# A recurrent mixer with a gated feed-forward block: chunk 0's two half runs replaced by a longer prelude and one run of the whole width

**Trace summary.** How to read it: one execution, slowest core, us unless ns; L and a number is a source line. 1 busy time by engine, 2 the same in 40 slices (tenths; PEclk the granted TensorE clock), 3 DMA queues, 4 the chain that set the end, 5 groups by cost and what they waited for, 6 DMA issues and landing times.

```text
span 1157.6 us, 13993 instructions
## 1 busy us (share of the span) xinstructions
PE 1082.1 (93%) x5366; PEld 554.7 (48%) x5450; DVE 622.5 (54%) x860; ACT 326.6 (28%) x405; POOL 307.0 (27%) x207
## 2 busy tenths in 40 slices
PE   5788768769999999999999999999999999999998
PEld 2367647544444444444444444444444444444443
DVE  6668437554654674475565484376466475341112
ACT  4375153215131423124222413133311503110000
POOL 0222102421352133411252124412162135311111
PEclk9799889889999999999999999999999999999999
DMA  8833200300110001100110001100110000000000
GB/s 332 292 121 126 83 1 2 109 1 37 37 55 19 5 33 37 73 2 37 37 73 1 37 1 37 73 2 37 37 73 1 37 1 1 1 1 37 1 1 36
DMA packets 19484, 55.62 MB, mean 48 GB/s; under 512 B 1504, under 2 KB 10848, under 8 KB 15712
## 3 DMA queue, kind: packets, MB, share of 16 engines
q1 hardware_dynamic: 19424, 54.73, 13.1%
HBM read 42.14 MB, written 12.58 MB: 47 GB/s over the span
## 4 chain that ended last, share of the span: by engine, by line
PE 78%; DVE 1%; issue 1%; POOL 0%; ACT 0%; DVEq 0%; POOLq 0%
PE po L448 9%; PE pg L440 9%; PE pl L440 9%; PE pg L438 9%; PE po L446 9%; PE pl L438 8%; PE pg L439 8%; PE po L447 8%; PE pl L439 8%; PE pst L375 1%; PE pst L418 0%; PE pst L413 0%; DVE xn L783 0%; DVE eb L777 0%; POOL psum L930 0%
## 5 line engine op out<-in xcount | busy, mean ns | idle before, releaser
L947 POOL TENSOR_TENSOR work<-work 128x512 bf16<-128x512 f32 (+1 forms) x144 | 203.8, 1416 | 695.0 <-DVE work L797 683.9
L790 DVE TENSOR_TENSOR work<-work,pl 128x512 f32<-128x512 f32 (+1 forms) x144 | 90.0, 625 | 441.3 <-PE pl L440 416.8
L573 ACT ACTIVATE work<-pg 128x512 f32<-128x512 f32 (+1 forms) x144 | 79.2, 550 | 657.4 <-PE pg L440 657.1
L438 PE MATMUL pg<-xn,w1h 128*128 128x512 f16 (+1 forms) x576 | 207.8, 361 | 22.9 <-issue 9.9
L440 PE MATMUL pg<-xn,w1l 128*128 128x512 f16 (+1 forms) x576 | 207.7, 361 | 1.6 <-issue 0.2
L440 PE MATMUL pl<-xn,w3l 128*128 128x512 f16 (+1 forms) x576 | 206.7, 359 | 1.4
L438 PE MATMUL pl<-xn,w3h 128*128 128x512 f16 (+1 forms) x576 | 206.9, 359 | 0.0
L448 PE MATMUL po<-work,w 128*128 128x512 f16 (+1 forms) x568 | 203.5, 358 | 1.5
L446 PE MATMUL po<-work,w 128*128 128x512 f16 (+1 forms) x568 | 203.7, 359 | 1.1 <-POOL work L947 1.1
L439 PE MATMUL pg<-xn,w1h 128*128 128x512 bf16 (+1 forms) x548 | 196.8, 359 | 0.0
L439 PE MATMUL pl<-xn,w3h 128*128 128x512 bf16 (+1 forms) x549 | 196.7, 358 | 0.0
(11 more groups left out here) (127 smaller groups left out, 966.6 us busy)
## 6 DMA issues: line engine op xcount, KB each, us to landing
v<-ctx_t SPq DMA_DIRECT2D x7, 1024.0 KB, 5.7
bv<-x_tok SPq DMA_DIRECT2D x7, 1024.0 KB, 4.8
xin<-x_t SPq DMA_DIRECT2D x7, 1024.0 KB, 7.0
out_t<-x SPq DMA_DIRECT2D x7, 1024.0 KB, 3.9
x<-w_t SPq DMA_DIRECT2D x6, 512.0 KB, 3.8
xn<-w_t SPq DMA_DIRECT2D x6, 512.0 KB, 3.5
w_turn<-work SPq DMA_DIRECT2D x2, 1024.0 KB, 5.6
bv<-x_tok SPq DMA_DIRECT2D x2, 512.0 KB, 4.2
```

What stands on the lines that cost most here:

```text
L438: pe.matmul(bank[:, 0:run.n], hi, nh, start=(k == 0), stop=False)
L573: act.activation(sg[:, j % 2, 0:run.n], pg[:, 0:run.n], ACT.Silu).then_inc(gated, 1)
L790: dve.tensor_tensor(hf[:, j % 2, run.cols], sg[:, j % 2, 0:run.n], pl[:, j % 2, 0:run.n], ALU.mult).then_inc(hidden, 1)
L947: pool.tensor_tensor(hl[:, j % HBUF, run.cols], hf[:, j % 2, run.cols], hh[:, j % HBUF, run.cols], ALU.subtract).then_inc(hid_lo, 1)
```

**Timings so far.**

| quantity | value |
| --- | --- |
| time, median of 3 | 1160.04 us (1158.57 to 1160.68) |
| time of the profiled execution | 1160.38 us |
| span in its trace | 1157.6 us |
| TensorE busy (PE) | 1082.1 us, 93% |
| VectorE (DVE), ScalarE (ACT), GpSimd (POOL) busy | 622.5, 326.6, 307.0 us |
| mean granted TensorE clock | 0.977 |
| TensorE's share of the chain that ended last | 78% |

**Reference program.**

```python
x = x + tanh(g_xattn[0]) * wkv(time_decay, time_first, layernorm(x), ctx)   # per channel, step by step over 256 tokens
# wkv: y_t = (aa + exp(u + k_t) v_t) / (bb + exp(u + k_t)), then aa, bb decay by exp(-exp(time_decay)) and take in exp(k_t) v_t, exp(k_t)
xn = layernorm(x)
hidden = fwht(silu(xn @ W1.T) * (xn @ W3.T))                                # 2048 wide, Walsh-Hadamard transform / sqrt(2048)
x = x + tanh(g_ffn[0]) * (hidden @ W2.T)
```

**Modification.** There are no half runs. The prelude does the fronts of both batches of chunk 0, and batch 0's up products of slots 0 to 3 (256 columns wide) are done in the prelude too, between the last eight tiles of W2. One run follows for chunk 0: its slots 0 to 3 do the up products of batch 1 alone, its slots 4 to 15 those of both batches at 512 columns, and all 16 down products are 512 wide; chunk 1's front lies within this run. The second norm of chunk 0 is made in token order: x1 is transposed, its moments are taken by VectorE's statistics, ScalarE normalises it, and it is transposed back. The low part of a tile of W2 is now the tile's bank less its high part by a TensorE product with minus the identity, copied out by ScalarE (`tile_lo`), where VectorE subtracted before; W2's tiles take three banks instead of four. There is one exponential per channel group instead of two, and the current token's weight is a per-channel factor in VectorE's operation after the scan (`with_token`). The order of the loads changes with these.

```diff
...
+            def cols(self, j):
+                if self.half and j < AHEAD:
+                    return slice(self.r * T, self.r * T + T)
+                return slice(0, TOK)
+
+            def n(self, j):
+                return T if self.half and j < AHEAD else TOK
 
...
+            def turn_x1(b):
+
+                pe.wait_ge(x1_done, b + 1)
+                if b == 0:
+                    wait_mixed(pe, TILES)
...
+            def turn_xn(b):
+
+                pe.wait_ge(x1_normed, JB * b + JB)
+                for m in range(2):
+                    for i in range(2):
+                        for n in range(JB):
+                            k, col = 2 * m + i, i * T + n * P
+                            mm = pe.transpose(turn_banks[m][:, col:col + P],
+                                              block_of(xt, b * JB + n)[:, k * P:(k + 1) * P], ident)
+                    mm.then_inc(xn_turned, 1)
...
             def mix_slots(i):
                 pe.wait_ge(turned[i // KT], 16)
-                if i < KT:
-                    wait_mixed(pe, TILES - KT + i + 1)
-                wait(pe, w2_lo, i - KT + 1)
-                pe.matmul(po[:, i % KT, :], across, tile_rows(i), start=True, stop=True).then_inc(blk_mm, 1)
+                if i < W2_BANKS:
+                    wait_mixed(pe, TILES)
+                wait(pe, w2_lo, i - W2_BANKS + 1)
+                pe.matmul(po[:, i % W2_BANKS, :], across, tile_rows(i), start=True, stop=False,
+                          skip_group_check=True).then_inc(blk_mm, 1)
+
+            def less_hi(i):
+
+                pe.wait_ge(w2_clamped, i + 1)
+                if i == 0:
+                    pe.wait_ge(minus_set, 1)
+                pe.matmul(tile_bank(i), minus[:, :], tile_home(w2h, i), start=False, stop=True,
+                          skip_group_check=True).then_inc(neg_mm, 1)
...
                         down_product(run, j - LAG)
                     elif not run.half:
                         down_product(run.previous(), SLOTS - LAG + j)
                     front_at(run, j, 2, front)
 
-            a = Run(0)
+            a, b = Run(0), Run(1)
             pe.wait_ge(ones_set, 1)
             pe.wait_ge(mats_loaded, 16)
             for i in range(2):
                 mix_rows(i)
             for m in range(2):
                 transposes(a, m)
-            for i in range(2, TILES):
+            for i in range(2, 8):
                 mix_rows(i)
-            for i in range(4):
+            for m in range(2):
+                transposes(b, m)
+            for i in range(8, TILES):
+                mix_rows(i)
+            for i in range(3):
                 mix_slots(i)
-            mean_half(a)
-            for i in range(4, 6):
+            turn_x1(0)
+            for i in range(3, 5):
+                less_hi(i - 3)
                 mix_slots(i)
-            var_by_token(a)
-            for i in range(6, 8):
+            turn_xn(0)
+            for i in range(5, 8):
+                less_hi(i - 3)
                 mix_slots(i)
-            spread_factors(a)
-            for i in range(8, TILES - LATE_TILES):
-                mix_slots(i)
-            ffn(a)
-            ffn(Run(1))
+            pe.wait_ge(xn_hi, 2)
+            pe.wait_ge(xn_lo, 2)
+            for j in range(LATE_PAIRS):
+                if j < AHEAD:
+                    ups(a, j)
+                    up(a, j, w3h, w3l, pl[:, j % 2, :], hidden, 2, lin)
+                for i in range(8 + 2 * j, 10 + 2 * j):
+                    less_hi(i - 3)
+                    mix_slots(i)
+            turn_x1(1)
+            for i in range(TILES - 3, TILES):
+                less_hi(i)
+            turn_xn(1)
+            ffn(b)
...
+            def tile_lo(i):
+                act.wait_ge(neg_mm, i + 1)
+                act.copy(tile_home(w2l, i), tile_bank(i)).then_inc(w2_lo, 1)
...
             tok_normalise(a)
-            act.wait_ge(biases, 2)
+            act.wait_ge(biases, 1)
             for m in range(2):
                 exps(a, m)
-            for i in range(ON_VECTOR, TILES):
+            act.wait_ge(limited, 1)
+            act.activation(weight, tfc, ACT.Exp).then_inc(cst_weight, 1)
+            tok_normalise(b)
+            for i in range(4, 7):
+                keep_rows(i)
+            for m in range(2):
+                exps(b, m)
+            for i in range(7, 9):
                 keep_rows(i)
             logs(a)
             inverses(a)
-            unit_hi(0)
-            unit_hi(1)
-            for i in range(4):
+            for i in range(9, TILES):
+                keep_rows(i)
+            for n in range(2):
+                unit_hi(n)
+            for i in range(3):
                 tile_hi(i)
-            squares(a)
-            for i in range(4, 8):
-                tile_hi(i)
-            norm_hi(a)
-            for i in range(8, TILES - LATE_TILES):
-                tile_hi(i)
-            ffn(a)
-            ffn(Run(1))
+            logs(b)
+            inverses(b)
+            tile_lo(0)
+            x1_normalise(0)
+            tile_hi(3)
+            tile_lo(1)
+            turned_hi(0)
+            tile_hi(4)
+            for n in range(2, 4):
+                unit_hi(n)
+            for i in range(2, 5):
+                tile_lo(i)
+                tile_hi(i + 3)
+            act.wait_ge(put[0], 16)
+            for j in range(LATE_PAIRS):
+                if j < AHEAD:
+                    silu(a, j)
+                for i in range(5 + 2 * j, 7 + 2 * j):
+                    tile_lo(i)
+                    tile_hi(i + 3)
+                if j in (2, 3):
+                    unit_hi(j + 2)
+            x1_normalise(1)
+            for i in range(TILES - 3, TILES):
+                tile_lo(i)
+            turned_hi(1)
+            ffn(b)
...
+            dve.tensor_scalar(bias, bias, SHIFT, None, ALU.add).then_inc(biases, 1)
             dve.wait_ge(cst_tanh, 1)
             dve.tensor_scalar(gt[:, 2:3], gt[:, 2:3], -1.0, None, ALU.mult).then_inc(gains, 1)
             dve.tensor_scalar(gt[:, 3:4], gt[:, 3:4], float(np.sqrt(0.5)), None, ALU.mult).then_inc(gains, 1)
+            dve.wait_ge(mats_loaded, 16)
+            dve.tensor_scalar(minus[:, :], ident, -1.0, None, ALU.mult).then_inc(minus_set, 1)
             dve.wait_ge(cst_decay, 1)
-            dve.wait_ge(pads_set, 3)
-            dve.tensor_copy(decays[:, :, 1:ROW], decay.unsqueeze(2).to_broadcast([P, KT, T])).then_inc(rows_decay, 1)
-            for i in range(2, ON_VECTOR):
+            dve.wait_ge(pads_set, 1)
+            dve.tensor_copy(decays[:, :, 2:ROW],
+                            decay.unsqueeze(2).to_broadcast([P, KT, T - 1])).then_inc(rows_decay, 1)
+            tok_moments_of(b)
+            for i in ON_VECTOR:
                 keep_rows(i)
             weigh(a)
-            scan(a, ea, scan_b)
-            scan(a, v, scan_a)
-            add_states(a)
-            unit_lo(0)
+            scan(a, ea, eb, scan_b)
+            with_token(a, ea, eb, scan_b, den_done)
+            scan(a, v, bv, scan_a)
+            with_token(a, v, bv, scan_a, num_done)
+            weigh(b)
             over(a)
             residual(a)
-            for i in range(2):
-                tile_lo(i)
-            centre(a)
-            for i in range(2, 4):
-                tile_lo(i)
-            rsqrt(a)
+            scan(b, ea, eb, scan_b)
+            with_token(b, ea, eb, scan_b, den_done)
+            x1_moments_of(0)
+            unit_lo(0)
             unit_lo(1)
-            normalise(a)
-            for i in range(4, 6):
-                tile_lo(i)
-            norm_lo(a)
-            for i in range(6, TILES - LATE_TILES):
-                tile_lo(i)
-            ffn(a)
-            ffn(Run(1))
+            turned_lo(0)
+            scan(b, v, bv, scan_a)
+            dve.wait_ge(put[0], 16)
+            dve.wait_ge(put[1], 16)
+            times_lin(a, 0)
+            hidden_hi(a, 0)
+            with_token(b, v, bv, scan_a, num_done)
+            unit_lo(2)
+            times_lin(a, 1)
+            hidden_hi(a, 1)
+            unit_lo(3)
+            over(b)
+            residual(b)
+            times_lin(a, 2)
+            hidden_hi(a, 2)
+            unit_lo(4)
+            times_lin(a, 3)
...
```

More of the change, by code:

```diff
@@ L26 @@
 HBUF = 4
+AHEAD = 4
 EPS = 1e-5
@@ L374, in transposes @@
                         col = i * T + n * P
-                        mm = pe.transpose(bank[:, col:col + P], xt[:, blk, k * P:(k + 1) * P], ident)
+                        mm = pe.transpose(bank[:, col:col + P], block_of(xt, blk)[:, k * P:(k + 1) * P], ident)
                 mm.then_inc(transposed, 1)
[L378 to L390, removed]
-                    for j in range(JB):
-                        for k in range(KT):
-                            mm = pe.matmul(pst[:, j:j + 1], batch_rows(ea, run.r)[:, k, j * P:(j + 1) * P],
-                                           ones[:, 0:1], start=(k == 0), stop=(k == KT - 1))
-                else:
```

(160 more changed lines are left out.)

443 lines of the change are left out of this document (207 added, 236 removed).

**Predicted.** After the first 256 us TensorE was taken as the bound. A 119 us whole-width run starting at 100 us puts the next run at 219 instead of 256: 37 us less than 1160, so 1123 us, range 1107 to 1141.

**After the run.** New time over old: 0.9742, so faster.

The changed kernel takes 1130.14 us (median) against 1159.51 us of the kernel before: a ratio of 0.9742, 95% interval 0.9723 to 0.9761, 29.4 us less. Its profiled execution took 1130.67 us, with a span of 1128.8 us against 1157.6. Of its four executions one was slow at 6499.8 us, which is not explained; the other three took 1128.78 to 1130.67 us, and the ratio rests on these.

A forecast was written before the change was run, and what follows sets the result against it.

The forecast's parts named there:

- this idle time: Half runs' second part, 150 to 256 us: TensorE busy only 74.27 of 106 us, at a granted clock of 0.90.
- The whole-width run: Chunk 0's single run: 10.6 us and 100 us of matmuls plus 8 us, 119 us from its start to the next.
- 8 us of allowance: Whole-width run: transposes and sums of the next front, late inputs and a clock not yet full may add 8 us.
- 9.4 us of low parts on ScalarE: Prelude: sixteen W2 low parts at 587 ns each put 9.4 us on ScalarE, while 10.5 us leave VectorE.
- batch 1's front of some 25 us: Prelude: batch 1's front comes in, two scans of 2.4 us and the rest of its chain, some 25 us.
- The exchange that the prediction feared: Rival: W2's tiles, one after another through three banks, drag the prelude to 145 us; time near 1168; slower 0.03.
- the sum: Whole-width run starts at 100 us and takes 119; next run starts at 219 us instead of 256, 37 us less.
- The serial chain of transposes, moments, normalising and casts: Prelude's end: this chain ends it, though batch 0's up-slots overlap a part of batch 1's front; no size of its own.
- The four up-slots: Prelude: batch 0's four up-slots, 10.6 us, overlap a part of batch 1's incoming front.
- The start of the half runs: Kernel before: half runs begin at about 62 us, where TensorE fills with matmuls, and last about 194 us to 256.
- the prelude's growth: Prelude: the whole-width run was put to start at 100 us, where the first half run began at 62.

**Why the prediction was right.**

The main cause of the measured 29.4 us is that TensorE no longer stands waiting for chunk 0's fronts: its two half runs, 197.5 us long, became one run of 123.4 us, while the prelude grew by only 44.2 us; from chunk 1 on next to nothing moved (901.8 and 902.9 us). In the half runs TensorE was idle for 47.2 of the 194 us from 62 to 256 us, in the new run for 8.5 of 123.5 us. The prediction read this idle time from the rows and built on it (74.27 us busy of 106); what TensorE waited for it did not say.

A part of that idle time was tried from the other side: the kernel before, with the fronts of batch 1 and chunk 1 cut from 256 to 16 tokens, fell by 13.5 us for batch 1's front and by 13.9 us more for chunk 1's (up to its residual). VectorE, ScalarE and GpSimd did these fronts in line with the slots' own steps. It does not account for the whole of the 74.1 us that chunk 0 lost. Some of that moved into the prelude and was not saved: batch 0's four up-slots, 10.6 us by estimate, and four of W2's tiles. The rest was not taken apart by runs: the trace of before shows further waits there for the second norm's dependent steps, which the cut left in place (3.7 and 3.4 us), and lower granted clocks (0.89 and 0.93 in the two half runs, 0.97 in the new run). That narrow matmuls were the cost is ruled out: with the changed kernel's 512-column matmuls of chunk 0 made as pairs of 256 columns, the time stayed at 1130.06 us. What the second norm in token order, the single exponential, the factor after the scan and the new order of loads are worth alone was not run.

Point by point:

- The whole-width run was predicted at 119 us, from 96 matmuls of 0.11 us and 456 of 0.22 and 8 us of allowance. It took 123.4: about 12.5 us came on top of the matmuls' 110.9. The matmuls were right; the allowance was too small. The wait for chunk 1's normalised input at the run's end alone was 6.0 us, behind VectorE's second norm (eleven steps of 0.7 to 1.0 us on 512 columns), and the run starts and ends below full clock (0.88 and 0.94). Moving that front one slot earlier took the wait away and set up another of 3.0 us at the norm's sum, with half clock after it: 1127.98 us, no gain that can be told.
- The prelude was predicted to end at 100 us and ended at 102.5, and that it came so near is in part luck. The reason given was 9.4 us of low parts on ScalarE and batch 1's front of some 25 us, to which a part of the up-slots came. The low parts do cost about what was said, but through a chain and not through ScalarE's time: W2's tiles go to and fro between TensorE and ScalarE, one tile in 3.3 us at half clock, because in the order of the two engines their steps never overlap. With the low parts put back on VectorE the prelude ended at 94.1 us and the kernel took 1122.20 us, so this part of the change costs about 8 us that other parts pay for. The exchange that the prediction feared, at 145 us for the prelude, is there, at a far smaller size. Left out of the sum were the four tiles of W2 that the kernel before makes in its first half run: two tiles with an up-slot took 7.05 us in the new prelude, so four are 14.1 us by estimate. What the other 35.8 of the prelude's 44.2 us are made of was not taken apart. The serial chain of transposes, moments, normalising and casts that was said to end the prelude does so: it runs from 92.49 us, after the last tile's product, to 102.52 us.
- The four up-slots were said to overlap a part of the prelude. Without them it ended 2.3 us earlier, the run grew by 7.1 us, and the kernel took 1142.70 us (7.8 of the 12.6 us more lie outside these two stages and are not explained). They cost the prelude little, yet not because they fit in waits: each lengthens the chain of tiles by 2.35 us, and what pays for it is TensorE's clock, at which a tile takes 2.35 us beside them and 3.3 us without.
- The start of the half runs was read as 62 us and was 58.3. The sum did not use it: it went from the end of the half runs at 256 us, which is right. But the prelude's growth, 38 us from one number to the other, was 44.2.

So the direction and the place were right, and the size was missed by 7 us (37 forecast, about 30 measured): 2.5 us in the prelude's end and 4.4 in the run.

**What to carry to other kernels.**

A sum that TensorE makes for the next stage stands in its queue like any product: if a slot is too short for the other engines' chain before it, TensorE waits (5.44 us for one such sum here). Narrow halves have slots half as long, and the waits for the norm's dependent steps did not get shorter here even when the fronts were cut to 16 tokens. Look for the stage where the busiest engine idles and ask which chain of small dependent steps it stands behind, and try each part of a change with many parts on its own: here one of them cost 8 us while the whole gained 29. Three banks did not make W2's tiles overlap here, because in the order of the two engines the next tile's product came only after the low part of an earlier tile, and that after the high part of the last. And before work that is put between the steps of a chain is called hidden, look at the chain: here it lay on it, and the clock paid.

**What the runs showed of the hardware.**

The independent up-slots in the prelude kept TensorE's clock up. Between 62 and about 100 us it was granted 0.88 of full speed with them and 0.54 in the run that took them out; the same product of a W2 tile (`po L459`) took 1.10 us beside them and 2.06 us without. Two tiles took 7.05 us with an up-slot between (two products of the chain at 67.19 and 74.24 us) and 6.6 us without, so the 2.6 us of an up-slot's matmuls cost 0.4 on balance. The clock's two levels, 1.2 and 2.4 GHz, fit those two times.
